# Selective scan: the order of two GpSimd products in a block, and the engine and piece size of the y evacuation

## The chip, the core and the metric

The kernel runs on one core of a Trainium2 chip. The metric is the device time of one execution in microseconds (us); the median of three runs before the change is 7790.65 us (7785.63 to 7802.62).

## What is computed

Two layers over a batch of 4 images of 64 x 64 positions with 128 channels. The first is a convolution and selective-scan block, the second causal attention with a running softmax followed by a mixture of eight experts. The change lies in the selective scan alone. Its recurrence, cut to what matters:

```
delta = softplus(delta + delta_bias)
def step(h, inp):                       # one position of 4096, for 4 images x 4 directions
    u_i, d_i, b_i, c_i = inp
    dA = exp(d_i[..., None] * A)        # A = -exp(A_log), 16 states per channel
    h = h * dA + (d_i * u_i)[..., None] * b_i[:, None, :]
    y = einsum('gdn,gn->gd', h, c_i)
    return (h, y)
```

The four directions are row order, column order and both reversed; they share delta, B and C. Merging, normalisation, gate and output projection follow in other stages.

## The kernel before

The program is five stages behind one another: `project_and_convolve`, `selective_scan`, `merge_directions`, `attend`, `experts`. The second one is the subject.

In `selective_scan` the 128 partitions hold 16 states x 8 groups (4 images x 2 channel halves of 128). A step of the recurrence covers 4 directions x 128 channels = 512 columns, cut into NCH = 3 chunks of channels (43, 43 and 42, so 172, 172 and 168 columns). The state lives in PSUM, two banks per chunk, used in turn by even and odd steps. The 4096 steps are 128 bodies of STEPS = 32 steps, a body is RING = 4 blocks of BLK = 8 steps, and each block has its slot q (0 to 3) in the rings `delta`, `decay`, `drive` and `bdiag`. What each engine does, in its own program order, tied together by semaphores alone:

- **GpSimd (POOL)**, once per block: the decay product `decay = delta * neg_a` (L146, 1024 columns), then `drive_columns` (L132, `bdiag`, the B terms spread on a diagonal), then on odd blocks `sum_columns` (L139, `cdiag`, the C terms of 16 steps). The decay product waits until VectorE has done the block that used the slot four blocks ago, and for the block's delta (DMA). `drive_columns` waits, on q = 0, for the body's B terms (`b_in`), and for TensorE to have done the block four blocks ago.
- **ScalarE (ACT)**, per step: three copies of the previous state from PSUM to `hcopy` (L165), each waiting for VectorE to have read that state; on each odd step also one exponential of two steps of decay, 256 columns (L160), for the block after the one that is running. The first exponential of a block waits for POOL's decay product of that block (`scaled`).
- **VectorE (DVE)**, per step: three products state = decay * old state (L204), each waiting for TensorE's addition to the old state (`added`), and for ACT's copy of the state that is overwritten (`copied`, one step behind). It also evacuates the y bank of the 16 steps before in four pieces of 128 columns (`evac_y`, L195), behind steps 5, 7, 9 and 11 of each 16.
- **TensorE (PE)**, per step: four matmuls per chunk add drive * B to the state (L240), and, spread over four steps, the products with C into one of two y banks (L228, `sum_chunk`).
- **SyncE (SP)** issues all DMAs of the stage in one queue. Per body: the B terms (`bstream`, L89), which wait until POOL has made all four `bdiag` blocks of the body before; then for each block the delta (L93, waits for the slot's old delta to be used), the drive in three parts (L99, waits for TensorE to have done the block four blocks ago), and behind blocks 0 and 2 a store of one y bank (`store_y`, L106, four DMAs, waits for `y_ready`).

The wait of the B terms and the block's fetches, in SP's order:

```
wait(sp, bd_ready, at(i,first,RING,0))
sp.dma_start(bstream[:,:,:], bterm_d[...]).then_inc(b_in,16)
for q in range(RING):
    wait(sp, scaled, at(i,first,RING,q-RING+1))
    sp.dma_start(delta[:,q,:], ...).then_inc(delta_in[q],16)
    if not first: sp.wait_ge(added[-1], i*STEPS+(q-RING+1)*BLK+2)
    ... three parts of drive ...
    if q in stores: store_y(i,q//2-3)
```

In the texts below block 4i+q is the block of slot q in body i, and a pair is two steps, from one exponential of ACT to the next; a body has 16 pairs.

Of the kernel before, what the change touches and what calls it, by code (L numbers as in the profile page):

```python
# [11 lines left out]
ACT=mybir.ActivationFunctionType; ALU=mybir.AluOpType  # L12
# [5 lines left out]
BLK=8; RING=4; STEPS=BLK*RING; Y_BLK=16  # L18
DECAY_SCALE=2.0**30; A_LOG_MOST=86.0
QUAD=4; COLS=32; HRING=16  # L20
Y_STEPS=(5,7,9,11); EXP_PART=2
PIECES=((1,0,0,5),(2,1,1,6),(3,2,2,7))

CHUNK_LO=(0,43,86,DH); NCH=len(CHUNK_LO)-1; CE=43
# [1 line left out]
def selective_scan(nc, L, delta_d, input_d, bterm_d, cmat_d, alog, mask_d, y_d):  # L26
# [3 lines left out]
    BODIES=L//STEPS; QUADS=STEPS//QUAD; Y_BODY=STEPS//Y_BLK; Y_QUADS=Y_BLK//QUAD; Y_STORE=16*QUAD  # L30
    HC=DIRS*CE
    with ExitStack() as ctx:
        def sb(name,shape,dt=F32): return ctx.enter_context(nc.sbuf_tensor("ss_"+name,shape,dt))
        def ps(name): return ctx.enter_context(nc.psum_tensor("ss_"+name,[128,512],F32))
        def sem(name): return ctx.enter_context(nc.semaphore("ss_"+name))
# [10 lines left out]
        ysb=sb("ysb",[128,2,512])  # L46
# [4 lines left out]
        ybank=[ps(f"y{i}") for i in range(2)]  # L51
# [10 lines left out]
        summed=[sem(f"summed{c}") for c in range(NCH)]  # L62
        y_ready=sem("y_ready"); y_out=[sem(f"y_out{i}") for i in range(2)]
        block=ctx.enter_context(nc.Block())

        def width(c): return CHUNK_LO[c+1]-CHUNK_LO[c]
# [3 lines left out]
        def flat(x,c): return x[:,0:DIRS*width(c)]  # L70
        def split(x,c): return flat(x,c).rearrange("p (k e) -> p k e",k=DIRS)
        def at(i, first, per, c):

            if first:
                return c if c>0 else None
            return i*per + c
        def wait(eng, s, v):
            if v is not None: eng.wait_ge(s, v)

        @block.sync  # L80
        def _(sp):
# [20 lines left out]
            def store_y(i,k):  # L102
                n=k%2
                sp.wait_ge(y_ready, (i*Y_BODY+k+1)*len(Y_STEPS))
                y=y_d(i*STEPS+k*Y_BLK).rearrange("(a r) g f -> r a g f",r=QUAD)
# [6 lines left out]
        @block.gpsimd  # L112
        def _(pool):
            pool.memset(zero_w[:,:],0.0).then_inc(zeroed,1)
            pool.memset(zero_x[:,:],0.0).then_inc(zeroed,1)
            pool.memset(bdiag[:,:,:,:,:],0.0).then_inc(zeroed,1)
            pool.memset(cdiag[:,:,:],0.0).then_inc(zeroed,1)
            pool.wait_ge(mask_in,16)
            pool.tensor_copy(bmask[:,:],cmask[0:TROWS,:]).then_inc(bmask_ready,1)
            pool.wait_ge(bmask_ready,1)  # L120
            pool.wait_ge(a_exp,1)
            pool.tensor_scalar(neg_a[:,:],neg_a[:,:],-1.0/DECAY_SCALE,None,ALU.mult).then_inc(a_clip,1)
            pool.wait_ge(a_clip,2)
            pool.wait_ge(zeroed,4)
            pool.wait_ge(c_in,16)
            def drive_columns(i,first,q):

                if q==0: pool.wait_ge(b_in, i*16+16)
                if not first: pool.wait_ge(added[-1], i*STEPS+(q-RING+1)*BLK+2)
                src=bstream[:,:,q*BLK:(q+1)*BLK].rearrange("p n t -> p t n").unsqueeze(3).broadcast_to((TROWS,BLK,N_STATE,GROUPS))  # L130
                m=bmask[:,:].unsqueeze(1).unsqueeze(1).broadcast_to((TROWS,BLK,N_STATE,GROUPS))
                pool.tensor_tensor(bdiag[0:TROWS,q],src,m,ALU.mult).then_inc(bd_ready,1)  # L132
            def sum_columns(i,first,b):

                wait(pool, summed[-1], at(i,first,QUADS,(b-1)*Y_QUADS))
                cd=cdiag[:,b,:].rearrange("p (a x) -> p a x",x=DIAG)[:,:,0:QUAD*COLS].rearrange("p a (r x) -> p a r x",r=QUAD)[:,:,:,0:GROUPS]
                c4=call[:,bass.ds(i*STEPS+b*Y_BLK,Y_BLK)].rearrange("p (a r) -> p a r",r=QUAD)
                shape=(128,Y_QUADS,QUAD,GROUPS)
                pool.tensor_tensor(cd, c4.unsqueeze(3).broadcast_to(shape), cmask[:,:].unsqueeze(1).unsqueeze(1).broadcast_to(shape),ALU.mult).then_inc(cd_ready,1)  # L139

            def body(i, first):
                for q in range(RING):
                    def steps(x): return x[:,q,:].rearrange("p (t d) -> p t d",d=DH)
                    wait(pool, decayed[-1], at(i,first,STEPS,(q-RING+1)*BLK))
                    pool.wait_ge(delta_in[q], i*16+16)
                    pool.tensor_tensor(steps(decay),steps(delta),neg_a[:,:].unsqueeze(1).broadcast_to((128,BLK,DH)),ALU.mult).then_inc(scaled,1)  # L146
                    drive_columns(i,first,q)
                    if q%2==1: sum_columns(i,first,q//2)
            body(0,True)
            with pool.Fori(1,BODIES) as i: body(i,False)  # L150

        @block.scalar
        def _(act):
            act.wait_ge(a_clip,1)
            act.activation(neg_a[:,:],alog_s[:,:],ACT.Exp).then_inc(a_exp,1)
            def exps(i,q,t):

                d=decay[:,q%RING,t*DH:(t+EXP_PART)*DH]
                if t==0: act.wait_ge(scaled,i*RING+q+1)
                act.activation(d,d,ACT.Exp,scale=DECAY_SCALE).then_inc(decay_ready,1)  # L160
            def copy(i,first,s,c):

                if s%QUAD==0: wait(act, summed[c], at(i,first,QUADS,(s-HRING)//QUAD+1))
                act.wait_ge(decayed[c], i*STEPS+s+1)
                act.activation(flat(hcopy[:,c,(s-1)%HRING,:],c),flat(state[c][(s-1)%2],c),ACT.Copy).then_inc(copied[c],1)  # L165
            def body(i,first):
                for s in range(STEPS):
                    q=s//BLK; t=s%BLK
                    for c in range(NCH):
                        if first and s==0: continue  # L170
                        copy(i,first,s,c)
                    if t%EXP_PART==EXP_PART-1 and not (first is None and q==RING-1): exps(i,q+1,t-EXP_PART+1)
            for t in range(0,BLK,EXP_PART): exps(0,0,t)
            body(0,True)
            with act.Fori(1,BODIES-1) as i: body(i,False)
            body(BODIES-1,None)
            for c in range(NCH):
                act.wait_ge(summed[c],(L-HRING)//QUAD+1)
                act.wait_ge(added[c],L+2)
                act.activation(flat(hcopy[:,c,(L-1)%HRING,:],c),flat(state[c][(L-1)%2],c),ACT.Copy).then_inc(copied[c],1)  # L180

        @block.vector
        def _(dve):
            dve.wait_ge(a_in,16)
            dve.tensor_scalar(alog_s[:,:],alog_s[:,:],A_LOG_MOST,None,ALU.min).then_inc(a_clip,1)

            for q in range(RING): dve.memset(drive[:,q,:],0.0).then_inc(drive_zero,1)
            def evac_y(i,first,b,k):

                n=b%2  # L190
                if k==0:
                    wait(dve, summed[-1], at(i,first,QUADS,(b+1)*Y_QUADS))
                    dve.wait_ge(y_out[n], (i+b//2+1)*Y_STORE)
                w=512//len(Y_STEPS)
                dve.tensor_copy(ysb[:,n,k*w:(k+1)*w],ybank[n][:,k*w:(k+1)*w]).then_inc(y_ready,1)  # L195
            def body(i,first):
                for s in range(STEPS):
                    q=s//BLK; t=s%BLK
                    for c in range(NCH):
                        if s%EXP_PART==0 and c==0: dve.wait_ge(decay_ready, i*(STEPS//EXP_PART)+s//EXP_PART+1)  # L200
                        dve.wait_ge(added[c], i*STEPS+s+2)
                        wait(dve, copied[c], at(i,first,STEPS,s-1))
                        a=decay[:,q,t*DH+CHUNK_LO[c]:t*DH+CHUNK_LO[c+1]].unsqueeze(1).broadcast_to((128,DIRS,width(c)))
                        op=dve.tensor_tensor(split(state[c][s%2],c),a,split(state[c][(s-1)%2],c),ALU.mult)  # L204
                        op.then_inc(decayed[c],1)
                    b=s//Y_BLK-1
                    if s%Y_BLK in Y_STEPS and not (first and b<0): evac_y(i,first,b,Y_STEPS.index(s%Y_BLK))
            body(0,True)
            with dve.Fori(1,BODIES-1) as i: body(i,False)
            body(BODIES-1,None)  # L210
            for k in range(len(Y_STEPS)): evac_y(BODIES-1,None,Y_BODY-1,k)

        @block.tensor
        def _(pe):
# [4 lines left out]
            def sum_chunk(i,first,m,c):  # L219
# [3 lines left out]
                if a==0 and c==0:  # L223
                    wait(pe, cd_ready, at(i,first,Y_BODY,b+1))
                    wait(pe, y_ready, at(i,first,Y_BODY*len(Y_STEPS),(b-1)*len(Y_STEPS)))
                for r in range(QUAD):
# [1039 lines left out]
```

## Time and profile before

| | |
|---|---|
| median of three runs | 7790.65 us (7785.63 to 7802.62) |
| profiled execution, its own time | 7783.06 us |
| span of its trace, first to last instruction | 7781.3 us |
| mean granted TensorE clock | 0.863 |
| instructions | 257855 |
| PE busy | 6299.6 us (81%) |
| DVE busy | 5930.1 us (76%) |
| ACT busy | 4782.9 us (61%) |
| POOL busy | 3413.3 us (44%) |

The trace is of one execution. Starts are counted from its first instruction. In the answers of the trace, merged rows give the start, the time from the first start to the last end, the engine and line, the operation with its tiles and shapes, the count, and in brackets the idle time of the engine ahead of it with what ended it. SPq is SP's queue of DMA issues. The scan's steps run from 1350.8 to about 5413 us of the span, a little over half of it; the stages ahead and behind are not touched.

### The profile page before, as it was taken

What the parts mean: (1) busy time and instruction counts of PE and PEld (TensorE: products, weight loads), DVE (VectorE), ACT (ScalarE), POOL (GpSimd) and SP (SyncE); (2) the same over time, 40 slices, a digit from 0 to 9 for tenths busy, and PEclk for the clock granted to TensorE, in tenths of its full rate; (3) what the DMA queues carried; (4) which work ended last, traced back from release to release, by engine and by line L of the source; (5) the groups of instructions that cost most, each with busy time, mean ns of one, the idle gap of its engine ahead of it and who ended that gap; (6) DMA issues with size and microseconds to landing.
All of it is one profiled execution on the core that took longest, in us unless ns stands there. A gap on an engine that the chain in (4) does not pass through costs nothing. (4 is left out here: it accounts for less than half of the span.)

```text
span 7781.3 us, 257855 instructions
## 1 busy us (share of the span) xinstructions
PE 6299.6 (81%) x83510; PEld 3179.3 (41%) x83510; DVE 5930.1 (76%) x17280; ACT 4782.9 (61%) x15714; POOL 3413.3 (44%) x2161
## 2 busy tenths in 40 slices
PE   6777867888888888888888888887557888988887
PEld 3433434444444444444444444443544333333444
DVE  6867767888888888888888888887654655656776
ACT  3444535988988999888888988887112333332000
POOL 1321304555555555555555555554543222222555
PEclk7567575999999999999999999998778999999888
DMA  3433526666666666666666666666993000000000
GB/s 83 164 110 115 158 76 196 131 135 133 137 132 134 135 133 138 135 134 132 133 132 133 131 132 134 132 135 137 264 245 82 17 11 14 12 15 20 28 27 26
DMA packets 708074, 869.56 MB, mean 112 GB/s; under 512 B 149648, under 2 KB 583712, under 8 KB 682528
## 3 DMA queue, kind: packets, MB, share of 16 engines
q1 hardware_dynamic: 690464, 850.66, 47.4%
q10 hardware_dynamic: 17408, 16.78, 0.6%
q8 instruction: 57, 0.93, 0.1%
q14 instruction: 145, 1.19, 0.0%
HBM read 615.58 MB, written 251.66 MB: 111 GB/s over the span
## 5 line engine op out<-in xcount | busy, mean ns | idle before, releaser
L204 DVE TENSOR_TENSOR ss_state<-ss_decay,ss_state 128x172 f32<-128x172 f32 (+1 forms) x12288 | 3394.7, 336 | 562.1 <-ACT ss_hcopy L165 365.2
L240 PE MATMUL ss_state<-ss_drive,ss_bdiag 128*32 128x172 bf16 (+1 forms) x49152 | 2896.2, 257 | 658.8 <-DVE ss_state L204 495.5
L165 ACT ACTIVATE ss_hcopy<-ss_state 128x172 f32<-128x172 f32 x12285 | 3188.0, 313 | 176.3 <-DVE ss_state L204 100.6
L240 PEld LDWEIGHTS ss_state<-ss_drive,ss_bdiag 128*32 128x32 bf16 x49152 | 1317.3, 96 | 2359.2 <-DVE ss_state L204 1580.5
L146 POOL TENSOR_TENSOR ss_decay<-ss_delta,ss_neg_a 128x1024 f32<-128x1024 f32 x512 | 1211.1, 2365 | 1812.1 <-DMA ss_delta<-scratch_delta 1634.0
L228 PE MATMUL ss_y<-ss_hcopy,ss_cdiag 128*32 128x172 f32 (+1 forms) x24576 | 1532.8, 328 | 2.5 <-issue 2.5
L160 ACT ACTIVATE ss_decay<-ss_decay 128x256 f32<-128x256 f32 x2048 | 838.0, 409 | 262.5 <-POOL ss_decay L146 261.7
L132 POOL TENSOR_TENSOR ss_bdiag<-ss_bstream,ss_bmask 48x1024 bf16<-48x1024 bf16 x512 | 967.3, 1889 | 0.0
L379 POOL TENSOR_TENSOR pc_du<-pc_du,pc_dp 128x1024 f32<-128x1024 f32 x128 | 292.5, 2287 | 1024.7 <-ACT pc_dp L433 1024.7
L228 PEld LDWEIGHTS ss_y<-ss_hcopy,ss_cdiag 128*32 128x32 f32 x24576 | 623.1, 113 | 25.7 <-issue 2.8
L878 POOL TENSOR_TENSOR at_ev<-at_v,at_er 128x1024 f32<-128x1024 f32 x128 | 241.5, 1897 | 627.1 <-DVE at_er L934 309.4
L897 ACT ACTIVATE at_v<-at_vb 128x1024 f32<-128x1024 f32 x128 | 131.2, 1025 | 420.1 <-PE at_vb L1003 417.6
L1177 PE MATMUL ex_eb<-ex_ew,ex_tt 128*128 128x512 f32 x512 | 304.9, 751 | 57.8 <-DVE ex_pr L1149 57.7
L433 ACT ACTIVATE pc_dp<-pc_du 128x1024 bf16<-128x1024 f32 x128 | 136.9, 1070 | 265.2 <-DMA scratch_drive<-pc_dp 181.5
L195 DVE COPY ss_ysb<-ss_y 128x128 f32<-128x128 f32 x1024 | 290.9, 284 | 1.7 <-PE ss_y L228 1.7
L1010 PE MATMUL at_wb<-at_ev,at_upto 128*128 128x512 f32 x512 | 250.5, 612 | 37.4 <-POOL at_ev L878 37.4
L1010 PE MATMUL at_wb<-at_ev,at_beyond 128*128 128x512 f32 x512 | 246.7, 604 | 33.5 <-DVE at_wr L943 33.5
L989 PE MATMUL at_kb<-at_tt,at_wk 128*128 128x512 f32 x512 | 251.6, 630 | 10.1 <-ACT at_tt L887 8.5
L1003 PE MATMUL at_vb<-at_wv,at_tt 128*128 128x512 f32 x512 | 251.2, 614 | 9.9 <-ACT at_v L897 9.9
L943 DVE TENSOR_TENSOR at_wr<-at_wb,at_er 128x1024 f32<-128x1024 f32 x128 | 156.5, 1223 | 121.2 <-PE at_wb L1010 120.2
L1086 POOL TENSOR_TENSOR ex_pr<-ex_pr 128x512 f32<-128x512 f32 x128 | 162.0, 1266 | 196.8 <-DVE ex_pr L1149 196.8
L947 DVE TENSOR_REDUCE at_mean<-at_wr 128x128 f32<-128x1024 f32 x128 | 244.9, 1913 | 2.8
(185 smaller groups left out, 6953.9 us busy)
## 6 DMA issues: line engine op xcount, KB each, us to landing
ss_delta<-scratch_delta SPq DMA_DIRECT2D x512, 512.0 KB, 10.3
scratch_drive<-pc_dp SPq DMA_DIRECT2D x128, 768.0 KB, 3.8
ss_drive<-scratch_drive SPq DMA_DIRECT2D x512, 192.0 KB
ss_drive<-scratch_drive SPq DMA_DIRECT2D x512, 128.0 KB
scratch_y<-ss_ysb SPq DMA_DIRECT2D x1024, 64.0 KB
ss_drive<-scratch_drive SPq DMA_DIRECT2D x512, 64.0 KB
md_ys<-scratch_y SPq DMA_DIRECT2D x128, 256.0 KB, 4.4
md_ys<-scratch_y SPq DMA_DIRECT2D x256, 128.0 KB, 3.9
```

What stands on the lines that cost most here:

```text
L132: pool.tensor_tensor(bdiag[0:TROWS,q],src,m,ALU.mult).then_inc(bd_ready,1)
L146: pool.tensor_tensor(steps(decay),steps(delta),neg_a[:,:].unsqueeze(1).broadcast_to((128,BLK,DH)),ALU.mult).then_inc(scaled,1)
L160: act.activation(d,d,ACT.Exp,scale=DECAY_SCALE).then_inc(decay_ready,1)
L165: act.activation(flat(hcopy[:,c,(s-1)%HRING,:],c),flat(state[c][(s-1)%2],c),ACT.Copy).then_inc(copied[c],1)
L195: dve.tensor_copy(ysb[:,n,k*w:(k+1)*w],ybank[n][:,k*w:(k+1)*w]).then_inc(y_ready,1)
L204: op=dve.tensor_tensor(split(state[c][s%2],c),a,split(state[c][(s-1)%2],c),ALU.mult)
L228: op=pe.matmul(of_chunk(ybank[b%2][r*COLS:(r+1)*COLS,:],c),cdiag[:,b%2,at0:at0+COLS],split(hcopy[:,c,(m*QUAD+r)%HRING,:],c),start=(a==0 an ...
L240: op=pe.matmul(split(state[c][s%2][rows,:],c),bdiag[:,q,t].rearrange("p n g -> p (n g)")[:,rows],of_chunk(drive[:,q,t*DIRS*DH:(t+1)*DIRS*D ...
L379: res.inc(pool.tensor_tensor(du[:,j%R,:],du[:,j%R,:],dp[:,j%R,0,:],ALU.subtract))
L989: k_full.inc(pe.matmul(kb[n%2][:,:],wk[:,h*CH:(h+1)*CH],tt[:,g%2,:],start=True,stop=True))
L1010: ins=pe.matmul(wb[:,n*512:(n+1)*512],(upto,beyond)[part][:,:],ev[:,j%2,n*512:(n+1)*512],start=(j==0 and part==0),stop=True,skip_group_che ...
L1177: ins=pe.matmul(eb_[j%2][:,n*512:(n+1)*512],tt[:,g%2,i*TILE:(i+1)*TILE],ew[:,n*512:(n+1)*512],start=True,stop=True)
```

## The change

Two edits, both in `selective_scan`. On POOL, `drive_columns` stands in front of the decay product of its block, with its waits. The y evacuation leaves DVE for ACT: it goes in two pieces of 256 columns (`Y_STEPS=(5,9)`) instead of four of 128, behind the copies of steps 5 and 9 of each 16 and in front of the exponential of the same step. `y_ready`'s counts follow from `len(Y_STEPS)`.

```diff
-Y_STEPS=(5,7,9,11); EXP_PART=2
+Y_STEPS=(5,9); EXP_PART=2
...
                     def steps(x): return x[:,q,:].rearrange("p (t d) -> p t d",d=DH)
+                    drive_columns(i,first,q)
                     wait(pool, decayed[-1], at(i,first,STEPS,(q-RING+1)*BLK))
                     pool.wait_ge(delta_in[q], i*16+16)
                     pool.tensor_tensor(steps(decay),steps(delta),neg_a[:,:].unsqueeze(1).broadcast_to((128,BLK,DH)),ALU.mult).then_inc(scaled,1)
-                    drive_columns(i,first,q)
                     if q%2==1: sum_columns(i,first,q//2)
...
+            def evac_y(i,first,b,k):
+
+                n=b%2
+                if k==0:
+                    wait(act, summed[-1], at(i,first,QUADS,(b+1)*Y_QUADS))
+                    act.wait_ge(y_out[n], (i+b//2+1)*Y_STORE)
+                w=512//len(Y_STEPS)
+                act.activation(ysb[:,n,k*w:(k+1)*w],ybank[n][:,k*w:(k+1)*w],ACT.Copy).then_inc(y_ready,1)
...
                         copy(i,first,s,c)
+                    b=s//Y_BLK-1
+                    if s%Y_BLK in Y_STEPS and not (first and b<0): evac_y(i,first,b,Y_STEPS.index(s%Y_BLK))
                     if t%EXP_PART==EXP_PART-1 and not (first is None and q==RING-1): exps(i,q+1,t-EXP_PART+1)
...
+            for k in range(len(Y_STEPS)): evac_y(BODIES-1,None,Y_BODY-1,k)
...
-            def evac_y(i,first,b,k):
-
-                n=b%2
-                if k==0:
-                    wait(dve, summed[-1], at(i,first,QUADS,(b+1)*Y_QUADS))
-                    dve.wait_ge(y_out[n], (i+b//2+1)*Y_STORE)
-                w=512//len(Y_STEPS)
-                dve.tensor_copy(ysb[:,n,k*w:(k+1)*w],ybank[n][:,k*w:(k+1)*w]).then_inc(y_ready,1)
...
-                    b=s//Y_BLK-1
-                    if s%Y_BLK in Y_STEPS and not (first and b<0): evac_y(i,first,b,Y_STEPS.index(s%Y_BLK))
...
-            for k in range(len(Y_STEPS)): evac_y(BODIES-1,None,Y_BODY-1,k)
```

## Rows read from the trace of the kernel before

**Rows 1.** Every product L204 of DVE: durations min/median/max in ns, first and last start

```profile
L204 DVE TENSOR_TENSOR ss_state<-ss_decay,ss_state x12288: 329/334/344, 1350.8 to 5412.6; 128x172 f32<-128x172 f32 x133, 128x168 f32<-128x168 f32 x66
```

**Rows 2.** Windows: stretch, length, busy us of each engine, TensorE clock, DMA share, GB/s

```profile
3020.00:3022.00 2.00, 1.84 (x40) 1.10 (x36) 1.58 (x6) 1.81 (x8) 0.00 (x0) 0.50 1.02 160
...
3088.00:3145.00 57.00, 47.97 (x1072) 23.44 (x1072) 50.66 (x195) 52.09 (x209) 32.55 (x19) 1.00 0.62 133
1350.00:5414.00 4064.00, 3412.87 (x73716) 1689.60 (x73720) 3506.36 (x13308) 3636.93 (x14336) 2247.10 (x1280) 0.93 0.64 133
```

**Rows 3.** Waits between engines, 1400 to 5400 us: total us, times, longest

```profile
POOL ss_decay L146 <- DMA ss_delta<-scratch_delta: 1612.7, 433, 7.6
...
DVE ss_state L204 <- ACT ss_hcopy L165: 363.9, 607, 3.7
ACT ss_decay L160 <- POOL ss_decay L146: 248.8, 157, 3.4
```

**Rows 4.** ACT, timeline of one body around its stall and behind it

```profile
3017.86 0.42 ACT L160 ACTIVATE ss_decay<-ss_decay 128x256 f32<-128x256 f32 x1 [1.99 <-POOL ss_decay L146]
...
3023.96 0.41 ACT L160 ACTIVATE ss_decay<-ss_decay 128x256 f32<-128x256 f32 x1
...
3025.95 0.41 ACT L160 ACTIVATE ss_decay<-ss_decay 128x256 f32<-128x256 f32 x1
...
3034.89 0.41 ACT L160 ACTIVATE ss_decay<-ss_decay 128x256 f32<-128x256 f32 x1
3035.19 1.58 ACT L165 ACTIVATE ss_hcopy<-ss_state 128x172 f32<-128x172 f32 x6
...
3043.80 0.41 ACT L160 ACTIVATE ss_decay<-ss_decay 128x256 f32<-128x256 f32 x1
```

**Rows 5.** POOL, timeline from the same body's start to its last decay product

```profile
3000.27 1.90 POOL L132 TENSOR_TENSOR ss_bdiag<-ss_bstream,ss_bmask 48x1024 bf16<-48x1024 bf16 x1
...
3006.72 1.88 POOL L132 TENSOR_TENSOR ss_bdiag<-ss_bstream,ss_bmask 48x1024 bf16<-48x1024 bf16 x1
...
3015.47 2.36 POOL L146 TENSOR_TENSOR ss_decay<-ss_delta,ss_neg_a 128x1024 f32<-128x1024 f32 x1 [6.49 <-DMA ss_delta<-scratch_delta]
...
3035.24 2.38 POOL L146 TENSOR_TENSOR ss_decay<-ss_delta,ss_neg_a 128x1024 f32<-128x1024 f32 x1 [2.36 <-DMA ss_delta<-scratch_delta]
```

**Rows 6.** SP's queue, timeline of the same body's issues

```profile
3008.78 0.68 SPq L89 DMA_DIRECT2D ss_bstream<-scratch_bterm  x1
3009.71 0.56 SPq L93 DMA_DIRECT2D ss_delta<-scratch_delta  x1
...
3020.08 3.28 SPq L106 DMA_DIRECT2D scratch_y<-ss_ysb  x4
3023.56 0.63 SPq L93 DMA_DIRECT2D ss_delta<-scratch_delta  x1
...
3039.64 0.67 SPq L89 DMA_DIRECT2D ss_bstream<-scratch_bterm  x1
```

**Rows 7.** Waits of SP's queue, 1400 to 5400 us: total us, times, longest

```profile
SPq L89 <- POOL ss_bdiag L132: 1795.4, 125, 17.1
```

**Rows 8.** DMA issues, 2000 to 5000 us: KB each, median us to landing

```profile
ss_delta<-scratch_delta SPq DMA_DIRECT2D x379, 512.0 KB, 9.9
...
ss_bstream<-scratch_bterm SPq DMA_DIRECT2D x95, 48.0 KB, 2.5
```

**Rows 9.** DVE, timeline across one piece of the y evacuation

```profile
3032.77 0.28 DVE L195 COPY ss_ysb<-ss_y 128x128 f32<-128x128 f32 x1
3032.97 1.67 DVE L204 TENSOR_TENSOR ss_state<-ss_decay,ss_state 128x172 f32<-128x172 f32 x6
```

**Rows 10.** ACT's groups by line and form, whole span: busy us, mean ns, idle before

```profile
L165 ACT ACTIVATE ss_hcopy<-ss_state 128x172 f32<-128x172 f32 x8190 | 2251.7, 312 | 142.8 <-DVE ss_state L204 68.3
...
L160 ACT ACTIVATE ss_decay<-ss_decay 128x256 f32<-128x256 f32 x2048 | 838.0, 409 | 262.5 <-POOL ss_decay L146 261.7
L891 ACT ACTIVATE at_kh<-at_kb 128x512 f32<-128x512 f32 x256 | 152.4, 597 | 93.6 <-PE at_kb L989 93.5
```

## The prediction

> **What bounds the kernel now.** I first looked for the stage: every state product lies between 1350.8 and 5412.6 us [rows 1], so the scan takes 4061.8 us, 31.73 us for each of 128 bodies. The chain that ended last lies wholly in the last stage and says nothing of the scan, so I read the scan by windows, then by waits. Over it ACT is busy 3636.93 of 4064 us (89%), DVE 3506.36 (86%), PE 3412.87 (84%), POOL 2247.10 (55%) [rows 2]. No engine is full; something makes them wait on each other.
>
> Next, ACT's timeline, because its exponentials mark the pairs. Between 3025.95 and 3043.80 us it starts ten pairs, 1.785 us each [rows 4]. A body at that pace would take 16 x 1.785 = 28.56 us, so 3.17 us of each body are something else. The waits name it: ACT waits for POOL's decay product 248.8 us in 4000 us [rows 3], and as 4000 us are 126 bodies, that is 1.97 us a body. In the body shown it is the 1.99 us in front of 3017.86 [rows 4]. What follows costs too: the granted clock is 0.50 at 3020 to 3022 us (1.2 instead of 2.4 GHz) [rows 2], behind the stall in which PE had nothing to do, and the three pairs from 3017.86 to 3023.96 take 6.10 us, 2.03 each instead of 1.785 [rows 4]. The pair 3023.96 to 3025.95 holds the loop's branch: 1.99, 0.21 over the steady pair. That part stays whatever the change does. So 3.17 - 0.21 = 2.96 us a body hang on the late decay product.
>
> Why is it late? POOL is busy about half the time, and waits for the delta 1612.7 us [rows 3]; the delta waits in SP's queue. SP stands at the fetch of the B terms for 1795.4 us, 125 times, 14.4 us a body, until POOL has made the last `bdiag` [rows 7], and the next deltas are queued behind it. The circle is visible in one body: the `bdiag` of block 3 starts at 3006.72 and ends at about 3008.6 [rows 5], the B terms go out at 3008.78 and delta 0 at 3009.71, delta 3 at 3023.56 behind three drives and two y stores [rows 6], its product starts at 3035.24 [rows 5], the `bdiag` behind that lets the next B terms out at 3039.64 [rows 6]: 30.86 us for one round. The compute could go round in 28.56 + 0.21 = 28.77. The fetch circle is the longer one, and it sets the body.
>
> **The change part by part.** *The moved `drive_columns`.* In the new order the `bdiag` of block 3 needs no delta of its own block. It can start when the decay product of block 2 has ended, which is where in the trace the `bdiag` of block 2 starts, 3000.27; it would then end at about 3002.2 instead of 3008.6, 6.4 us earlier, already with all else left in place [rows 5]. The late delta 0 was missed by 1.97 us on average and 3.4 us at most [rows 3]. So even this first step covers the stall. The circle then opens altogether: SP's fetch of B terms no longer waits behind the landing of delta 3, but for the `bdiag` of block 3, whose last condition is that TensorE has finished the block of the same slot in the body before. That comes some 15 steps earlier than where SP gets it now, and from then on SP is held by the progress of the compute (drive slots, y stores).
>
> What may now be late instead? I followed the queue with steps of 0.93 us and landings of 9.9 us [rows 8]. Deltas 1 and 3 are the tightest, because each is queued behind a y store (3.28 us of SP, [rows 6]) which waits for an evacuation behind step 9 or 25 of the body. Delta 1 goes out at about step 14 of the body before its own, lands near step 25, its product ends near step 28, and ACT wants it at step 33: 4 to 5 us to spare. Delta 3 is alike; 0 and 2 have more. The `bdiag` in front of the product adds 1.89 us to its block only where delta is in first, and on q = 0 the B terms land 2.5 us after issue against the delta's 9.9 [rows 8], so it fits into the wait for the delta. POOL's work a block is unchanged (2.4 + 1.9, and 0.4 on odd blocks) against 7.4 us available. Value taken: the 2.96 us go, 0 left; bound the other way: all of them stay.
>
> *The evacuation taken from DVE.* Four pieces lie between 3025.95 and 3034.89: five pairs in 8.94 us, 1.788 each. The five behind, to 3043.80, have none and take 8.91, 1.782 [rows 4]. A piece holds DVE for 0.20 us (3032.77 to the product at 3032.97, [rows 9]), but the pair doesn't notice, for DVE catches up while ACT does its exponential. What leaves DVE is worth 0.06 us a body, which the 2.96 contains; not 8 x 0.20 = 1.6.
>
> *The evacuation given to ACT.* Four of 256 columns a body. The trace has no copy of 256 from PSUM. Between 172 columns (312 ns) and 512 (597) the slope is 0.84 ns a column [rows 10], so 382 ns. The next instruction starts before the end: the exponential of 0.41 us at 3034.89 is followed at 3035.19, 0.10 earlier than its end [rows 4]. So a piece takes 0.28 us of ACT. Is it on the path? The pair is a round through both engines: exponential, copy, DVE's product, copy of the next step, exponential. DVE may be only one step ahead, so whatever stands in front of the exponential lengthens the round in full. I take 4 x 0.28 = 1.12 us, plus 0.03 for the two waits in front of each first piece (an estimate from the 0.03 that five pairs with DVE's pieces were over the others), 1.18 a body. Bounds: 0 if the lead hides it, and 4 x 0.41 + 0.06 = 1.70 if each takes its whole time, as the exponential's row of 409 ns.
>
> There is a rule against this edit: the Trainium skill, "Perfetto Trace Analysis", section "Identifying the Most-Contended Engine", takes the engine with the highest occupancy as the one to relieve. The windows agree that this is ACT in the scan, and the edit loads it further; the rule and the round above say the same of this half, and differ in the first half only if ACT's occupancy is the bound and the fetch circle isn't.
>
> *Sum.* 2.96 - 1.18 = 1.78 us a body, x 128 = 228 us. The profiled execution's own 7783.06 becomes 7555; its span of 7781.3 is 1.8 shorter, and it is 7.6 below the median, from which the forecast is counted: 7790.65 - 228 = 7563 us. The store's tail and the last evacuation at the end of the stage move by less than 1 us.
>
> **The rivals.** *Evacuation hidden.* The stall goes and ACT's lead swallows the pieces: 2.96 x 128 = 379, 7412 us. For it: ACT has idle tenths in the mean. Against: they lie in the stalls, and the steady pair shows copies chained to DVE.
>
> *Half the stall stays*, because the delta behind a y store comes late: 1.48 - 1.18 = 0.30 a body, 38 us, 7752. For it: SP's queue is in order and delta 3 took 11.7 us to its product [rows 5, 6]. Against: 4 to 5 us to spare.
>
> *The stall stays whole and the evacuations are paid for.* Mechanism: ACT waits as long as before because the first delta's product is late through its own transfer, not through SP's order. 1.18 x 128 = 151 us slower, 7942. It decides from 1.78 us of stall left in each body. Against: 6.49 us of POOL's idleness end with a delta that was issued only at 3009.71 [rows 5, 6]. This is also the time that the skill's rule of the most-contended engine gives, if ACT's occupancy were what binds.
>
> *The clock falls in the new gaps.* Each piece leaves PE 0.28 us more without work. If each brought a fall of the clock like that at 3020 over two pairs, 8 x 0.25 (2.03 against 1.785) = 2.0 us a body are lost: 0.2 x 128 = 28 us slower, 7819. It decides from seven slow pairs of sixteen. Against: from 3088 to 3145 the clock stays at 1.00 with all of its pairs' short gaps [rows 2].
>
> **How the numbers follow.** Forecast (both terms about as sized, 7500 to 7630): 0.73. Evacuation hidden: 0.07. Half the stall: 0.09. Whole stall: 0.06. Clock: 0.05. The range takes the first two, 0.80, with its lower end at the hidden case and the upper end above the bound of the evacuation (2.96 - 1.70 = 1.26, 161 us, 7629) and a third of the stall left (1.98 - 1.18, 102 us, 7688): 7410 to 7690. Changes within 0.2% (16 us) can hardly be told from none. Faster: 0.73 + 0.07 + 0.09, less 0.01 for what comes out nearer to none, 0.88; within 0.2%: 0.02; slower: 0.10.
>
> **What the profile after would show.** The first edit right: ACT's wait for POOL's decay product falls from 249 us to under 20; SP's wait at the B terms from 14.4 us a body to under 5, and its waits for TensorE and for the evacuation grow in its place; the clock in the scan rises from 0.93 to 0.99 or more. The second: `ss_ysb` copies of ACT near 380 ns; pairs that hold one take 2.06 us, the others stay at 1.78; a body takes 29.9 us and the scan 3834. DVE's busy time falls without any gain from it. The prediction is wrong if ACT still waits for POOL, if pairs without a piece grow over 1.8 (the clock), or if pairs with one don't grow.

## The result, and the profile after

The changed kernel takes 7532.27 us (median of 4 runs, 7529.98 to 7539.59) against 7795.25 for the one before: ratio 0.9665, 95% interval 0.9648 to 0.9682. It is 263 us faster where 228 were forecast, and lies within the range. The profiled execution is the slowest of its four: 7539.59 us, span 7537.8.

The products of VectorE again give the length of the scan (durations in ns, first and last start), and the window over it the clock:

```profile
L207 DVE TENSOR_TENSOR ss_state<-ss_decay,ss_state x12288: 328/335/343, 1354.5 to 5159.2; 128x172 f32<-128x172 f32 x133, 128x168 f32<-128x168 f32 x66
```

```profile
1350.00:5155.00 3805.00, 3269.55 (x73596) 1615.47 (x73596) 3378.47 (x12273) 3663.03 (x14826) 2257.49 (x1280) 1.00 0.70 142
```

3804.7 us are 29.72 us a body, against 31.73 in [rows 1], and TensorE's granted clock is 1.00 over the whole scan (2.4 GHz) instead of 0.93 [rows 2]: the falls to 0.50 have gone with the stalls ahead of them (122 recorded stretches at 0.50 in the scan before, none after). ACT is now busy 3663 of 3805 us, 96%.

The group of ACT's exponentials on the page (busy us, mean ns, idle ahead and who ended it), which answers to 262.5 us in [rows 10]:

```profile
L160 ACT ACTIVATE ss_decay<-ss_decay 128x256 f32<-128x256 f32 x2048 | 841.0, 411 | 14.8 <-POOL ss_decay L147 14.8
```

And the waits between engines, 1400 to 5100 us (total us, times, longest), which answer to [rows 3]; ACT waits for POOL in none of them:

```profile
POOL ss_decay L147 <- DMA ss_delta<-scratch_delta: 827.9, 299, 5.2
POOL ss_bdiag L132 <- PE ss_state L240: 477.0, 251, 3.4
...
DVE ss_state L207 <- ACT ss_hcopy L165: 282.4, 1248, 0.4
...
POOL ss_bdiag L132 <- DMA ss_bstream<-scratch_bterm: 38.4, 63, 2.0
```

The longest wait of DVE for ACT was 3.7 us and is 0.4. The times doubled for two reasons: behind a piece on ACT, DVE now waits 0.26 or 0.39 us (484 of its waits between 1400 and 5000 us), and DVE has no pieces of its own left to fill the wait of 0.16 us that an ordinary pair has (729 of its waits in that stretch, 394 before). SP's queue over the same stretch answers to [rows 7]:

```profile
SPq L99 <- PE ss_state L240: 1351.7, 498, 5.2
SPq L106 <- ACT ss_ysb L173: 173.5, 249, 0.7
SPq L89 <- POOL ss_bdiag L132: 45.5, 124, 1.7
```

SP stood 1795.4 us at the B terms and stands 45.5. What holds it now is the progress of the compute: 1351.7 us for TensorE to free a drive slot. One round of SP and POOL shows the order, SP's queue first:

```profile
2993.78 0.68 SPq L89 DMA_DIRECT2D ss_bstream<-scratch_bterm  x1
...
3019.68 0.63 SPq L93 DMA_DIRECT2D ss_delta<-scratch_delta  x1
3021.54 1.11 SPq L99 DMA_DIRECT2D ss_drive<-scratch_drive  x3
3023.49 0.68 SPq L89 DMA_DIRECT2D ss_bstream<-scratch_bterm  x1
```

```profile
3021.43 1.89 POOL L132 TENSOR_TENSOR ss_bdiag<-ss_bstream,ss_bmask 48x1024 bf16<-48x1024 bf16 x1 [2.83 <-PE ss_state L240]
3028.24 2.37 POOL L147 TENSOR_TENSOR ss_decay<-ss_delta,ss_neg_a 128x1024 f32<-128x1024 f32 x1 [4.92 <-DMA ss_delta<-scratch_delta]
```

Delta 3 goes out at 3019.68 and isn't used before 3028.24, but the `bdiag` of block 3 runs at 3021.43 and lets the B terms out at 3023.49. In [rows 5] and [rows 6] that fetch had to wait until behind the product at 3035.24. The delta's median landing fell as well, from 9.9 us [rows 8] to 7.3:

```profile
ss_delta<-scratch_delta SPq DMA_DIRECT2D x404, 512.0 KB, 7.3
...
ss_bstream<-scratch_bterm SPq DMA_DIRECT2D x101, 48.0 KB, 6.6
```

Last, ACT's timeline with and without a piece of the evacuation, which answers to [rows 4]:

```profile
2999.09 0.41 ACT L160 ACTIVATE ss_decay<-ss_decay 128x256 f32<-128x256 f32 x1
3000.87 0.38 ACT L173 ACTIVATE ss_ysb<-ss_y 128x256 f32<-128x256 f32 x1
3001.13 0.42 ACT L160 ACTIVATE ss_decay<-ss_decay 128x256 f32<-128x256 f32 x1
3002.92 0.41 ACT L160 ACTIVATE ss_decay<-ss_decay 128x256 f32<-128x256 f32 x1
...
3010.04 0.41 ACT L160 ACTIVATE ss_decay<-ss_decay 128x256 f32<-128x256 f32 x1
```

The pair 2999.09 to 3001.13 holds a piece and takes 2.04 us; the four from 3002.92 to 3010.04 hold none and take 1.78 each. The piece stands 0.26 us ahead of its exponential, all of it in the pair.

### The profile page after: what moved, and what is told of

The parts are those of the page before. It is cut to its first block and busy times, and to the rows that moved or that the text cites. A ratio compares the mean times of both kernels' runs of the same rounds, so it can differ in the third digit from the quotient of the medians.

```text
span 7537.8 us, 257218 instructions
## 1 busy us (share of the span) xinstructions
PE 6174.0 (82%) x83510; PEld 3116.2 (41%) x83510; DVE 5803.1 (77%) x16256; ACT 4814.0 (64%) x16226; POOL 3422.7 (45%) x2161
## 5 line engine op out<-in xcount | busy, mean ns | idle before, releaser
L240 PE MATMUL ss_state<-ss_drive,ss_bdiag 128*32 128x172 bf16 (+1 forms) x49152 | 2856.0, 246 | 543.1 <-DVE ss_state L207 411.7
L165 ACT ACTIVATE ss_hcopy<-ss_state 128x172 f32<-128x172 f32 x12285 | 3108.2, 314 | 136.4 <-DVE ss_state L207 1.9
L240 PEld LDWEIGHTS ss_state<-ss_drive,ss_bdiag 128*32 128x32 bf16 x49152 | 1276.5, 93 | 2179.2 <-DVE ss_state L207 1349.0
L228 PE MATMUL ss_y<-ss_hcopy,ss_cdiag 128*32 128x172 f32 (+1 forms) x24576 | 1428.3, 308 | 0.0
L160 ACT ACTIVATE ss_decay<-ss_decay 128x256 f32<-128x256 f32 x2048 | 841.0, 411 | 14.8 <-POOL ss_decay L147 14.8
L228 PEld LDWEIGHTS ss_y<-ss_hcopy,ss_cdiag 128*32 128x32 f32 x24576 | 589.3, 108 | 21.0 <-ACT ss_hcopy L190 0.3
L490 DVE SCALAR_TENSOR_TENSOR pc_xa<-pc_padded,pc_conv_w,pc_xa 128x2048 f32<-128x2048 f32 x96 | 220.4, 2346 | 1.1
```

Of the source, the lines that this page charges most:

```text
L228: op=pe.matmul(of_chunk(ybank[b%2][r*COLS:(r+1)*COLS,:],c),cdiag[:,b%2,at0:at0+COLS],split(hcopy[:,c,(m*QUAD+r)%HRING,:],c),start=(a==0 an ...
L240: op=pe.matmul(split(state[c][s%2][rows,:],c),bdiag[:,q,t].rearrange("p n g -> p (n g)")[:,rows],of_chunk(drive[:,q,t*DIRS*DH:(t+1)*DIRS*D ...
```

## The experiments

Each was timed beside the kernel before, and ratios are to it. Its median was 7790.90 us beside the first four experiments below, 7794.75 beside the next three and 7799.37 beside the last three, so a difference across these groups can be off by some 9 us.

**The new order alone.**

```diff
 # the kernel before, with
+                    drive_columns(i,first,q)
                     wait(pool, decayed[-1], at(i,first,STEPS,(q-RING+1)*BLK))
...
-                    drive_columns(i,first,q)
```

> The new order on GpSimd alone; the y evacuation stays on VectorE in four pieces of 128. Theory (the evacuation on ScalarE lengthens the round of the two engines, the pieces on VectorE are covered): pairs with a piece return from 2.04 to 1.79 us, a body from 29.72 to about 28.7, so about 130 us faster than the changed kernel: 7395 to 7425 us. Rival 1 (relieving VectorE was worth its 0.20 us a piece, so without it VectorE sets the pair): 8 x 0.20 = 1.6 us a body back, 1.06 saved, 7600 us. Rival 2 (the clock falls again once the pace is higher): between 7450 and 7550, with stretches at 0.50 in the scan.

Measured: 7423.67 us, ratio 0.9522 (0.9506 to 0.9538), 109 us faster than the changed kernel. Its products on DVE:

```profile
L204 DVE TENSOR_TENSOR ss_state<-ss_decay,ss_state x12288: 328/334/343, 1353.0 to 5048.9; 128x172 f32<-128x172 f32 x133, 128x168 f32<-128x168 f32 x66
```

3695.9 us are 28.87 a body. Against 31.73 that is 2.86 us saved (2.96 forecast for this edit). The time is far from the 7600 us of the first rival, and the clock is 1.00 over the scan, against the second. So the evacuation on ScalarE takes back 29.72 - 28.87 = 0.85 us a body.

**The evacuation on ScalarE alone.**

```diff
 # the changed kernel, with the old order
-                    drive_columns(i,first,q)
                     wait(pool, decayed[-1], at(i,first,STEPS,(q-RING+1)*BLK))
...
+                    drive_columns(i,first,q)
```

> The y evacuation on ScalarE in two pieces of 256 alone; GpSimd keeps the old order. Theory (the fetch circle through SP's wait for the last bdiag sets the body, whatever the two compute engines take under it): the evacuations fill time that was stall, ScalarE's wait for the decay product falls by about as much as the pieces cost, and the time is 7795 us within 30. Rival (the two costs add, as the sum of the prediction treats them): 4 x 0.26 us a body, 136 us slower, 7930 us, with ScalarE's wait for GpSimd still near 249 us.

Measured: 7790.31 us, ratio 0.9997 (0.9987 to 1.0008). Its waits, 1400 to 5000 us:

```profile
ACT ss_decay L160 <- POOL ss_decay L146: 133.6, 123, 2.8
```

That line was 248.8 us over 4000 [rows 3], so 0.062 us per us of scan, and is 0.037. The body stays, the stall in it shrinks: as long as the fetch circle sets the body, the pieces cost nothing. The costs of the two edits don't add; the second appears only once the first has opened the circle.

**Only the last block in the new order.**

```diff
+                    if q==3: drive_columns(i,first,q)
                     wait(pool, decayed[-1], at(i,first,STEPS,(q-RING+1)*BLK))
...
-                    drive_columns(i,first,q)
+                    if q!=3: drive_columns(i,first,q)
```

> The new order on the last block of each body alone (q = 3), evacuation on VectorE as before. Theory (what counts is that the last bdiag no longer waits for the last delta, for only that one frees the fetch of the B terms): the same as the new order on all blocks within 0.3%, 7395 to 7430 us. Rival (the gain comes from all four blocks, a bdiag in each wait for a delta): about a quarter of it, 7700 us.

Measured: 7423.43 us, ratio 0.9522 (0.9506 to 0.9538): the whole of the gain. SP's wait at the B terms falls to 238.2 us between 1400 and 5000 us.

**All blocks but the last in the new order** (the same edit with q!=3 and q==3 exchanged).

> The new order on blocks 0 to 2 of each body, the old one on block 3, evacuation on VectorE as before. Theory: the last bdiag still stands behind the landing of the last delta, the circle stays closed, and the time is that of the kernel before within 40 us, 7755 to 7835. Rival (gain from all blocks): three quarters of it, 7500 us.

Measured: 7797.19 us, ratio 1.0004 (0.9994 to 1.0013): none of it. Its SP still stands at the B terms, 1400 to 5000 us:

```profile
SPq L89 <- POOL ss_bdiag L132: 1613.4, 113, 17.1
```

With the one above, this settles the circle: it is the last `bdiag` of a body, through SP's wait at the B terms, and nothing else in the order.

**The pieces behind even steps.**

```diff
-Y_STEPS=(5,9); EXP_PART=2
+Y_STEPS=(6,10); EXP_PART=2
```

> The changed kernel with the two pieces behind the copies of steps 6 and 10 of each 16, where ScalarE has no exponential behind them. Theory as in the prediction (anything put into ScalarE's round lengthens it in full): the same as the changed kernel, 7532 us within 15, pairs with a piece still 2.04. Rival (the lead of one step covers a piece that does not stand beside the exponential, since an even step has slack of ScalarE against VectorE's pitch of 0.25 a chunk): the pieces cost a third or less, 7440 us or below.

Measured: 7423.37 us, ratio 0.9527 (0.9511 to 0.9543). My theory fell and the rival held. ScalarE's timeline around one piece:

```profile
3010.94 0.41 ACT L160 ACTIVATE ss_decay<-ss_decay 128x256 f32<-128x256 f32 x1
3011.24 0.76 ACT L165 ACTIVATE ss_hcopy<-ss_state 128x172 f32<-128x172 f32 x3
3011.90 0.38 ACT L173 ACTIVATE ss_ysb<-ss_y 128x256 f32<-128x256 f32 x1
3012.16 0.73 ACT L165 ACTIVATE ss_hcopy<-ss_state 128x172 f32<-128x172 f32 x3
3012.74 0.45 ACT L160 ACTIVATE ss_decay<-ss_decay 128x256 f32<-128x256 f32 x1
...
3015.45 0.41 ACT L173 ACTIVATE ss_ysb<-ss_y 128x256 f32<-128x256 f32 x1
...
3018.20 0.41 ACT L160 ACTIVATE ss_decay<-ss_decay 128x256 f32<-128x256 f32 x1
```

The same piece of 0.38 us, and the pair from 3010.94 to 3012.74 takes 1.80 us. In an even step ScalarE would have waited for VectorE's next product; the piece fills most of that wait, and the copies behind it run closer together. It is not quite free, because part of its cost lands in the pair behind: the four pairs from 3010.94 to 3018.20 hold two pieces and take 7.26 us, 0.14 more than four steady ones. Over the whole scan (3698.3 us between the first and last product, 28.89 a body, against the changed kernel's 29.72 less its 4 x 0.26, 28.68) the four pieces cost about 0.21 us a body, 0.05 each. That is about what the pieces cost on VectorE in the new order alone. So it is the place, not the engine, that cost the changed kernel its 109 us.

**The new order, two pieces of 256 on VectorE** (the new order alone with `Y_STEPS=(5,9)`).

> The new order on GpSimd, evacuation on VectorE in two pieces of 256. Theory (VectorE has about 0.2 us to spare in a pair, used up by a piece of 128 at 0.20): a piece of 256 takes 0.13 us more, which shows: 4 x 0.1 us a body, some 50 us slower than with four pieces, 7455 us. Rival (VectorE's spare time covers 256 too): equal to the new order alone, 7410 us.

Measured: 7457.74 us, ratio 0.957 (0.9554 to 0.9586), 34 us slower than with four pieces of 128. VectorE's copy of 256 columns takes 418 ns where 128 took 284. Its spare time in a pair covers most of the short piece and less of the long one: each of the four pairs with a long piece takes 1.90 us (mean over 110 bodies of the trace), 0.12 over the steady 1.78.

**Four pieces of 128 on ScalarE** (the changed kernel with `Y_STEPS=(5,7,9,11)`).

> The changed kernel with ScalarE's evacuation in four pieces of 128 instead of two of 256. Theory (each piece is in the round with its fixed part; 0.84 ns a column and 0.05 us fixed by the 0.264 us of a 256 piece): a piece costs 0.16 us, 8 make 1.25 us a body against 1.06: some 25 us slower than the changed kernel, 7557 us. Rival (a short piece fits into slack of the odd step and costs nothing): 7410 us.

Measured: 7569.33 us, ratio 0.9713 (0.9697 to 0.9729), 37 us slower than two pieces of 256 (25 forecast). A piece of 128 takes 271 ns, and a pair with one takes 1.95 us, 0.17 over the steady one where 0.16 was forecast. Eight times 0.17 is more than four times 0.26: beside the exponential every piece is paid for, and two short ones cost more than a long one.

**The exponential of one step in every step.**

```diff
 # the new order alone, with
-Y_STEPS=(5,7,9,11); EXP_PART=2
+Y_STEPS=(5,7,9,11); EXP_PART=1
```

> The new order alone (evacuation on VectorE in four pieces) with the exponential of one step (128 columns) behind every step instead of two steps (256) behind every odd one. Theory (the pair is a round: start of the exponential to the next copy 0.31, one copy to the copy of the next step through VectorE 0.785, two chunks at 0.25, 0.21 to the next exponential; a short exponential in every step fits beside the 0.785, so a step takes 0.80 to 0.84 instead of 0.89): a body 26 to 27 us, 7080 to 7200 us, although ScalarE gets 2048 instructions more and its summed busy time grows. Rival 1 (ScalarE's occupancy is the bound): 2048 fixed parts of 0.1 us more, 7630 us. Rival 2 (the fetches become late at the faster pace): ScalarE's wait for GpSimd comes back, 7350 us or more.

Measured: 7354.68 us, ratio 0.9425 (0.9409 to 0.9441): faster than both kernels of the study, 178 us under the changed one, but 155 us short of the range's upper end. The direction is the theory's (more instructions on the busiest engine, and less time), its size isn't. The time would also fit the second rival (7350 or more), but not by its mechanism: ScalarE's wait for GpSimd doesn't appear in the waits, so the fetches keep up. The window over most of the scan:

```profile
1350.00:4900.00 3550.00, 3264.64 (x72160) 1583.87 (x72163) 3462.30 (x13032) 3523.62 (x16047) 2217.83 (x1259) 1.00 0.77 150
```

ScalarE is busy 99% and VectorE 98%: here at last both are full. The step shows the floor, ScalarE's timeline:

```profile
3010.60 0.31 ACT L160 ACTIVATE ss_decay<-ss_decay 128x128 f32<-128x128 f32 x1
...
3011.48 0.30 ACT L160 ACTIVATE ss_decay<-ss_decay 128x128 f32<-128x128 f32 x1
...
3012.32 0.30 ACT L160 ACTIVATE ss_decay<-ss_decay 128x128 f32<-128x128 f32 x1
...
3013.21 0.30 ACT L160 ACTIVATE ss_decay<-ss_decay 128x128 f32<-128x128 f32 x1
...
3014.01 0.31 ACT L160 ACTIVATE ss_decay<-ss_decay 128x128 f32<-128x128 f32 x1
...
3016.62 0.30 ACT L160 ACTIVATE ss_decay<-ss_decay 128x128 f32<-128x128 f32 x1
...
3023.74 0.30 ACT L160 ACTIVATE ss_decay<-ss_decay 128x128 f32<-128x128 f32 x1
```

The four steps from 3010.60 to 3014.01 take 0.88, 0.84, 0.89 and 0.80 us, 0.85 in the mean. They hold no piece of the evacuation, for VectorE makes nothing but products there:

```profile
3008.69 7.62 DVE L204 TENSOR_TENSOR ss_state<-ss_decay,ss_state 128x172 f32<-128x172 f32 x27
```

The eight steps from 3016.62 to 3023.74 hold four pieces on VectorE and take 7.12 us, 0.89 each, so a piece now costs about 0.08 us. The forecast of 0.80 to 0.84 a step thus missed twice: even a step without a piece is slower, and it had nothing for the pieces (0.20 us of VectorE each), which have little spare time left to hide in.

**The exponential of four steps** (the new order alone with `EXP_PART=4`).

> The new order alone with the exponential of four steps (512 columns, 0.62 us) behind every fourth step. Theory (round of four steps: 0.52 to the next copy, three times 0.785, 0.49 and 0.21, 3.57 us, just two pairs of 1.78): no change against the new order alone, 7424 us within 40. Rival (ScalarE's occupancy is the bound): 1024 fixed parts of 0.1 us fewer, 7320 us.

Measured: 7559.58 us, ratio 0.9691 (0.9674 to 0.9707), 136 us slower than the new order alone, so neither. Occupancy is refuted as the bound here, since fewer and larger instructions made it slower. The round of four steps was mis-sized:

```profile
3011.73 0.62 ACT L160 ACTIVATE ss_decay<-ss_decay 128x512 f32<-128x512 f32 x1
...
3015.56 0.62 ACT L160 ACTIVATE ss_decay<-ss_decay 128x512 f32<-128x512 f32 x1
...
3019.23 0.62 ACT L160 ACTIVATE ss_decay<-ss_decay 128x512 f32<-128x512 f32 x1
```

It takes 3.67 us and not 3.57: in its last step ScalarE's copies start 0.29 us apart (3018.45, 3018.74 and 3019.03), not the 0.25 that I took from the pair, which is 0.08 of the 0.10. Why they drift apart isn't shown. In the stretch ahead of it, with VectorE's pieces, the round is longer still: 3.83 us from 3011.73 to 3015.56.

**Pieces on ScalarE behind even steps and the short exponentials** (the changed kernel with `Y_STEPS=(6,10); EXP_PART=1`).

> The changed kernel with the two pieces behind steps 6 and 10 and the exponential of one step behind every step. Theory: with an exponential in every step ScalarE has no spare time in even steps any more, so a piece costs its 0.26 us again, 4 x 0.26 us a body: some 135 us slower than the new order alone with the short exponentials, whose evacuation is on VectorE. Rival (it stays hidden): equal to that kernel within 20 us.

Measured: 7422.88 us, ratio 0.9513 (0.9498 to 0.9529), 68 us slower than the short exponentials with the evacuation on VectorE. That is half of the forecast 135, but not because the pieces stayed half hidden. ScalarE's timeline:

```profile
3009.95 0.31 ACT L160 ACTIVATE ss_decay<-ss_decay 128x128 f32<-128x128 f32 x1
...
3010.93 0.38 ACT L173 ACTIVATE ss_ysb<-ss_y 128x256 f32<-128x256 f32 x1
...
3015.65 0.34 ACT L160 ACTIVATE ss_decay<-ss_decay 128x128 f32<-128x128 f32 x1
```

The six steps from 3009.95 to 3015.65 hold two pieces (the second at 3014.61) and take 5.70 us where six of 0.85 take 5.10. A piece costs 0.30 us, a little more than the 0.26 forecast. What the forecast left out is that the kernel it is compared with pays for its own pieces, eight of about 0.08 on VectorE: 4 x 0.30 - 8 x 0.08 = 0.56 us a body, 72 us, against the 68 measured.

## Why the prediction was right, point by point

**The stall and its cause.** Right. The fetch circle through the last `bdiag` and SP's wait at the B terms set the body: the order of one block of four brings all of the gain, the order of the other three none, and ScalarE's wait for the decay product falls from 262.5 us over the span to 14.8. The term of 2.96 us a body measured 2.86 by the new order alone. That nothing else came late is also right: delta 0 to 3 keep POOL waiting, but never ACT.

**The clock.** Right: 0.93 to 1.00. It came with the stall: the kernel with the new order on all blocks but the last keeps the stall, and its scan has 117 recorded stretches at 0.50; the new order alone has none. The gaps that the pieces make don't bring the clock down. How the 2.86 us divide between the stall itself and the slower clock behind it stays open, for no run has the one without the other.

**The evacuation taken from DVE.** Right that it is worth little against 8 x 0.20 = 1.6 us, but 0.06 was too small. In the kernel with the new order alone ScalarE's exponentials stand like this:

```profile
3021.17 0.41 ACT L160 ACTIVATE ss_decay<-ss_decay 128x256 f32<-128x256 f32 x1
3022.99 0.41 ACT L160 ACTIVATE ss_decay<-ss_decay 128x256 f32<-128x256 f32 x1
3024.77 0.41 ACT L160 ACTIVATE ss_decay<-ss_decay 128x256 f32<-128x256 f32 x1
3026.67 0.41 ACT L160 ACTIVATE ss_decay<-ss_decay 128x256 f32<-128x256 f32 x1
```

One pair is 1.82 and one 1.90, where 1.78 is the steady one; the first such pair of the body (3006.89 to 3008.70) is 1.81. Together they are 0.19 us a body, where the prediction had 0.06: the five pairs that I read [rows 4] hold one of 1.81 and not the one of 1.90. That one is in the trace before too:

```profile
3019.76 0.41 ACT L160 ACTIVATE ss_decay<-ss_decay 128x256 f32<-128x256 f32 x1
```

It runs from 3017.86 to 3019.76, and the prediction counted it among the three pairs that the stall had made slow. Its 0.12 us did not go with the stall, which accounts for about the 0.10 by which the stall was sized too high.

**The evacuation given to ACT.** The mechanism was right, the size a little high: a piece takes 378 ns (382 forecast), a pair with one 2.04 us (2.06 forecast), so 4 x 0.26 = 1.04 us a body and not 1.18. The changed kernel and the new order alone differ by 0.85, which is 1.04 less the 0.19 that the pieces cost on VectorE in the latter.

**The sum.** 2.86 - 0.85 = 2.01 us a body, 257 us, against 1.78 and 228. The medians differ by 263. So the forecast took the stall 0.10 too high (13 us) and the net cost of the evacuation 0.33 too high (42 us). The two errors work against each other, so the total is closer than the second term; that is luck. With the 6 us between 257 and the medians' 263 they make the 35 us that the forecast lacks.

**A step that failed, beside the sum.** "DVE may be only one step ahead, so whatever stands in front of the exponential lengthens the round in full" held for this kernel. But I read it as a property of the engine, as the expectation for the even steps shows, and gave the hidden case 0.07 without asking where in the pair ScalarE has time. One step further in the same program the same pieces cost 0.05 us each instead of 0.26. And the sum treated the edits as independent; the evacuation alone cost nothing.

**The rule of the most-contended engine** (the Trainium skill, "Perfetto Trace Analysis", section "Identifying the Most-Contended Engine"). ScalarE had the highest occupancy before, 89%. Loading it further alone changed nothing (ratio 0.9997), and giving it 2048 instructions more, in shorter pieces, brought 69 us (7423.67 to 7354.68). The runs here agree with the rule only in the kernels with the short exponentials, where ScalarE reaches 99% and the pieces on it cost 0.30 us each; in the faster of the two VectorE is at 98%, so even there ScalarE isn't singled out.

## What to carry to other kernels

Follow a wait back through every queue that it passes: a product of 1.9 us on an engine that was half idle, placed behind a wait for a transfer that it didn't need, held the issue of all later transfers. Where two engines hand work to and fro, a moved instruction costs by its place in the round, so try it at the step where its engine would wait anyway before giving up on the engine. And test the halves of a change alone: here one half carried 367 us (7790.90 to 7423.67), and the other took 109 of them back.

## What the runs showed that I had not expected

- An evacuation of 256 columns costs ScalarE's round 0.26 us behind an odd step and about 0.05 behind an even one, of which 0.02 is in its own pair and the rest in the next.
- The longer exponential, 622 ns for 512 columns against two of about 410 for 256 each, makes the kernel 136 us slower, and the shorter one, 304 ns for 128, makes it 69 us faster, though the summed time on ScalarE goes the other way.
- The small fetch of B terms lands later after the change, 6.6 us instead of 2.5 at the median, and the large one of delta earlier, 7.3 instead of 9.9. The later B terms do no harm: POOL waits 38.4 us in all for them.
